# Third layer's counting in smaller steps: waits per tile, unchecked register loads, low one-hots in two buffers, count products at six places

### Which function is being tuned?

```python
def _L2_gnn_ref(node_feats, src, dst, etype, basis_w, w_comp, loop_w, bias, ...):
    W = jnp.einsum('rb,bio->rio', w_comp, basis_w)
    xW = jnp.einsum('ni,rio->nro', x, W)
    msg = xW[src, etype]
    agg = jax.ops.segment_sum(msg, dst, num_segments=N)
    h = jax.nn.relu(agg + x @ loop_w + bias)
    ...
def _L3_gnn_ref(...):                 # fourth layer: two of these
    msg_sum = jax.ops.segment_sum(x[src], dst, num_segments=n)
    ...
```

### What was edited?

- The low one-hots (`HOT_LO`) get a second buffer; all of a step's are made earlier, in the step before.
- ScalarE waits, before it takes a tile out, for the correction of a tile four or five back, where it waited for all corrections before the step. VectorE waits for each tile's take-out by itself, where it waited for the last of the step, and alternates corrections with the key one-hots of the next step; the first four come ahead of the addition of the batch.
- TensorE does the count products of a step at six places: before the weight products, in the middle of them, after them, after each unit of one-hot products, and (a sixth tile) after the placing. Before, two stood together after the weight products and the rest after the units. ScalarE takes out the first two ahead of its copy of the weight products.
- `meta_of`, with which all engines load registers in all rounds, leaves out the run-time check of the value's bounds.
- SyncE stores the table of the fourth layer's first round before it loads the first two counted blocks. In the second round the order stays.

```diff
+        HOT_LO = [at... for at in (PACK[...], SPARE[...])]
+        FREE_OF = [-5] * 5 + [-4] * 5 + [-4] * 6
...
# meta_of
                                                                 engines=[engine.engine], min_val=0, max_val=most,
+                                                                 skip_runtime_bounds_check_because="VectorE clamps what meta holds")
...
# SyncE, load_all
+                if m.n == 0:
+                    store_rows(t, f)
                 for e in range(2):
                     load(m, e, e)
-                store_rows(t, f)
+                if m.n == 1:
+                    store_rows(t, f)
...
# ScalarE, take_out
-                if n == 0 and (not isinstance(t, int) or t > 0):
-                    act.wait_ge(mx_cor, t)
+                if not isinstance(t, int) or FREE_OF[j] + t > 0:
+                    act.wait_ge(mx_cor, d * PAIR + (j + FREE_OF[j]))
                     act.sem_inc(near_passed, 1)
...
# ScalarE, step
+                    if tiles:
+                        offsets = offsets_of(act, i, tiles)
+                        for n in range(2):
+                            take_out(i, n, tiles[n], offsets)
                     if 1 <= now <= BATCHES:
                         act.wait_ge(made_ps, K)
...
                     if tiles:
-                        offsets = offsets_of(act, i, tiles)
-                        for n in range(2):
-                            take_out(i, n, tiles[n], offsets)
+                        take_out(i, 2, tiles[2], offsets)
...
-                                for at in range(2 + 2 * n, 4 if n == 0 else len(tiles)):
+                                for at in range(3 + n, 4 if n == 0 else len(tiles)):
                                     take_out(i, at, tiles[at], offsets)
...
# TensorE, step
+                    if tiles:
+                        count_tile(i, c, 0, tiles[0])
+                        if isinstance(k, int) and k == 0:
+                            count_tile(i, c, 1, tiles[1])
                     if 1 <= now <= BATCHES:
...
                         for t in range(r.rels):
                             ins = nc.tensor.matmul(PS[:, 4, 0:P], ...)
+                            if tiles and 2 * t + 2 == r.rels:
+                                count_tile(i, c, 1, tiles[1])
                         ins.then_inc(made_ps, 1)
                     if tiles:
-                        for n in range(2):
-                            count_tile(i, n, tiles[n])
+                        count_tile(i, c, 2, tiles[2])
...
                             if tiles:
-                                for at in range(2 + 2 * n, 4 if n == 0 else len(tiles)):
-                                    count_tile(i, at, tiles[at])
+                                count_tile(i, c, 3 + n, tiles[3 + n])
...
+                    for n in range(5, len(tiles)):
+                        count_tile(i, c, n, tiles[n])
...
# VectorE
+            def correct(d, c, n, offset):
+
+                j = TILES_OF[c][n]
+                dve.wait_ge(mx_out, d * PAIR + (j + 1))
+                if j == 0:
+                    dve.sem_inc(mx_cor, 1)
+                    return
+                dve.sem_inc(near_passed, 1)
+                dve.wait_ge(mx_cor, d * PAIR + j)
+                column = MADE_HALVES[:, :, :, bass.ds(offset, 1)].rearrange("p a h o -> p (a h) o")
+                dve.tensor_tensor(column, column, SIDE[:, n, :].unsqueeze(2), ALU.add).then_inc(mx_cor, 1)
...
+                    if counting and now < BATCHES:
+                        offsets = offsets_of(dve, i, TILES_OF[c]) if TILES_OF[c] else []
+                        if TILES_OF[(c + 1) % FOUR]:
+                            low_tiles(i, (c + 1) % FOUR)
+                        count_some(i, c, range(0, 4), offsets)
                     if 1 <= now <= BATCHES:
                         base, = meta_of(dve, k - 1, 1, 1)
                         dve.wait_ge(placed, K)
...
                     if counting and now < BATCHES:
-                        mine, later = TILES_OF[c], TILES_OF[(c + 1) % FOUR]
-                        if mine:
-                            offsets = offsets_of(dve, i, mine)
-                            dve.wait_ge(mx_out, i * PAIR + (mine[-1] + 1))
-                            dve.sem_inc(near_passed, 1)
-                        if later:
-                            hot_tiles(i, later, range(2))
-                        if mine:
-                            correct(i, mine, offsets)
-                        if later:
-                            hot_tiles(i, later, range(2, len(later)))
+                        count_some(i, c, range(4, HOTS), offsets)
+
+                def count_some(i, c, some, offsets):
+
+                    mine, later = TILES_OF[c], TILES_OF[(c + 1) % FOUR]
+                    for n in some:
+                        if n < len(mine):
+                            correct(i, c, n, offsets[n])
+                        if n < len(later):
+                            key_tile(i, (c + 1) % FOUR, n)
```

More of the change, by code:

```diff
@@ L203, in build @@
         LOGITS = WR[:, 3 * NL * BLOCKS // 2:5 * NL * BLOCKS // 2]
-        SPARE = sb("SPARE", [P, 8 * P + 96])
+        SPARE = sb("SPARE", [P, 8 * P + 112])
         AW = SPARE[:, 0:3 * P].bitcast(BF16).rearrange("p (b j s h) -> p b j s h", b=2, j=G, s=3)
@@ L317, in build @@
                     SPARE[:, (b - 4) * KEYS // 2:(b - 3) * KEYS // 2]).bitcast(BF16) for b in range(HOTS)]
-        HOT_LO = PACK[:, ROWB * P + 2 * KEYS:ROWB * P + 2 * KEYS + HOTS * P // 2].bitcast(BF16).rearrange("p (j n) -> p j n", j=HOTS)
         SIDE = SPARE[:, KEYS:KEYS + HOTS * NHI // 2].bitcast(BF16).rearrange("p (j h) -> p j h", j=HOTS)
+        low_at = KEYS + HOTS * NHI // 2
+        HOT_LO = [at.bitcast(BF16).rearrange("p (j n) -> p j n", j=HOTS)
+                  for at in (PACK[:, ROWB * P + 2 * KEYS:ROWB * P + 2 * KEYS + HOTS * P // 2], SPARE[:, low_at:low_at + HOTS * P // 2])]
         MADE_UP = ROOM[:, 2 * NODES_P + R8 * P:2 * NODES_P + R8 * P + COUNTED].bitcast(BF16)
@@ L586, in meta_of @@
             _, values = nc.values_load_multi_w_load_instructions(meta[0:1, bass.ds(k, 1), at:at + n].rearrange("o k m -> o (k m)"),
-                                                                 engines=[engine.engine], min_val=0, max_val=most)
+                                                                 engines=[engine.engine], min_val=0, max_val=most,
+                                                                 skip_runtime_bounds_check_because="VectorE clamps what meta holds")
             return values
@@ L992, in step @@
                     here = r.first if isinstance(i, int) else 1
+                    tiles = TILES_OF[c] if counting and now < BATCHES else range(0)
+                    if tiles:
+                        offsets = offsets_of(act, i, tiles)
+                        for n in range(2):
+                            take_out(i, n, tiles[n], offsets)
                     if 1 <= now <= BATCHES:
@@ L997, in step @@
                         act.copy(MADE[1 - b][:, :], PS[:, 4, 0:P]).then_inc(made_sb, 1)
-                    tiles = TILES_OF[c] if counting and now < BATCHES else range(0)
                     if tiles:
-                        offsets = offsets_of(act, i, tiles)
-                        for n in range(2):
-                            take_out(i, n, tiles[n], offsets)
+                        take_out(i, 2, tiles[2], offsets)
                     if now < BATCHES:
@@ L1337, in _, with count_tile @@
             pe.wait_ge(degree, 2)
-            def count_tile(d, n, j):
+            def count_tile(d, c, n, j):
                 t = d * PAIR + j
@@ L1345, in count_tile @@
                 for a in range(2):
-                    ins = nc.tensor.matmul(PS[:, 2 + a, 0:KEYS // 2], HOT_LO[:, n, :], HOT_KEY[n][:, a * KEYS // 2:(a + 1) * KEYS // 2],
+                    ins = nc.tensor.matmul(PS[:, 2 + a, 0:KEYS // 2], HOT_LO[c % 2][:, n, :], HOT_KEY[n][:, a * KEYS // 2:(a + 1) * KEYS // 2],
                                            start=True, stop=True)
@@ L1935, in _, with low_tiles, key_tile @@
             dve.reciprocal(inv_degree[:, :], inv_degree[:, :]).then_inc(degree, 1)
-            def hot_tiles(d, tiles, some):
-                n0 = d * (CYCLE * G) + tiles[0]
+            def low_tiles(d, c):
+                tiles = TILES_OF[c]
                 m = len(tiles)
[L1941 to L1954, removed]
+                dve.tensor_tensor(HOT_LO[c % 2][:, 0:m, :], mid(iota_h[:, 0:P], m),
+                                  last(lo_col[:, bass.ds(d * (CYCLE * G) + tiles[0], m)], P), ALU.is_equal)
+            def key_tile(d, c, n):
+                column = bass.ds(d * (CYCLE * G) + TILES_OF[c][n], 1)
+                dve.tensor_scalar(HOT_KEY[n], iota_h[:, :], near_col[:, column], None, ALU.is_equal).then_inc(mx_hot, 1)
+            def correct(d, c, n, offset):
[8 more added lines that the diff above has]
```

(1 more changed line is left out.)

### What does the profiler show before the change?

How to read it: one execution, slowest core, us unless ns; L and a number is a source line. 1 busy time by engine, 2 the same in 40 slices (tenths; PEclk the granted TensorE clock), 3 DMA queues, 4 the chain that set the end, 5 groups by cost and what they waited for, 6 DMA issues and landing times. The chain is left out here.

```text
span 6381.1 us, 116473 instructions
## 1 busy us (share of the span) xinstructions
PE 4386.8 (69%) x25432; PEld 3624.8 (57%) x25433; DVE 2671.0 (42%) x9398; ACT 1784.3 (28%) x5020; POOL 4172.8 (65%) x4271
## 2 busy tenths in 40 slices
PE   4488888878877785666666765565555557776776
PEld 3377777767776774555555554444444445555554
DVE  6643333333333332666666553433344352223222
ACT  0022222222222223444444353333333330001001
POOL 3067777757777773777777656555555537776777
PEclk6599999999999996555666677777777779898988
DMA  3066666642222212333333322222222224444443
GB/s 78 3 171 158 154 158 157 156 113 53 53 53 53 53 52 47 87 84 83 83 85 83 81 60 75 72 68 63 72 73 73 71 95 139 139 132 131 132 139 101
DMA packets 383128, 595.38 MB, mean 93 GB/s; under 512 B 120483, under 2 KB 289988, under 8 KB 372420
## 3 DMA queue, kind: packets, MB, share of 16 engines
q0 software_dynamic: 133120, 276.30, 16.9%
q1 hardware_dynamic: 245156, 310.79, 16.5%
q10 hardware_dynamic: 4128, 1.75, 0.1%
HBM read 519.07 MB, written 69.42 MB: 92 GB/s over the span
## 5 line engine op out<-in xcount | busy, mean ns | idle before, releaser
L1404 PE MATMUL PS<-ROOM 128*128 128x128 f32 x8320 | 1058.4, 287 | 171.9 <-ACT ROOM L1010 103.5
L1404 PEld LDWEIGHTS PS<-ROOM 128*128 128x128 f32 x8320 | 999.2, 199 | 237.4 <-ACT ROOM L1010 124.1
L839 POOL DMA_INDIRECT GB<-table,IDX x832 | 801.1, 963 | 393.6 <-issue 245.9
L1010 ACT COPY ROOM<-PS 128x512 f32<-128x512 f32 x1040 | 609.9, 586 | 890.5 <-PE PS L1418 890.1
L839 POOL DMA_INDIRECT ROOM<-table,IDX x416 | 402.7, 968 | 376.4 <-ACT IDX L986 252.2
L839 POOL DMA_INDIRECT GB<-in_x,IDX x416 | 402.9, 969 | 370.8 <-ACT IDX L986 234.7
L2058 DVE TENSOR_TENSOR ROOM<-ROOM,PS 128x128 f32 x312 | 89.6, 287 | 1121.4 <-PE PS L1429 1107.2
L811 POOL DMA_INDIRECT GB<-table,IDX x416 | 417.0, 1002 | 170.9 <-issue 125.2
L1346 PE MATMUL PS<-PACK 128*128 128x300 bf16 x624 | 186.8, 396 | 479.3 <-ACT SPARE L981 253.7
L799 POOL DMA_INDIRECT GB<-table_gat,IDX x416 | 429.1, 1032 | 127.7 <-issue 124.7
L811 POOL DMA_INDIRECT ROOM<-table,IDX x416 | 418.1, 1005 | 126.8 <-issue 125.9
(11 more groups left out here) (410 smaller groups left out, 8165.0 us busy)
## 6 DMA issues: line engine op xcount, KB each, us to landing
H<-one_over SPq DMA_DIRECT2D x416, 128.0 KB
ROOM<-one_over SPq DMA_DIRECT2D x416, 128.0 KB
neighbours<-ROOM SPq DMA_DIRECT2D x26, 1700.0 KB, 6.3
ROOM<-neighbours SPq DMA_DIRECT2D x26, 1700.0 KB
PACK<-neighbours SPq DMA_DIRECT2D x26, 1700.0 KB
ROOM<-local_row SPq DMA_DIRECT2D x104, 256.0 KB
GB<-table,IDX POOLq DMA_INDIRECT x1248, 2.5
ROOM<-table,IDX POOLq DMA_INDIRECT x832
```

Source lines behind the costliest of these rows:

```text
L839: pool.indirect_dma_start(out=r.rows[c][:, j * P:(j + 1) * P], out_offset=None, in_=r.dram[:, :], in_offset=bass.IndirectOffsetOnAxis(ap=I ...
L1010: act.copy(to.rearrange("p r (j d) -> p r j d", j=r.per), of.rearrange("p (j d r) -> p r j d", j=r.per, d=NEAR))\
L1404: ins = nc.tensor.matmul(PS[:, 4, 0:P], r.near[1 - b][:, t * P:(t + 1) * P], r.weights[:, t * P:(t + 1) * P], start=t == 0, stop=t == r.re ...
```

### What were the times without the change?

| what | value |
|---|---|
| median of 3 runs | 6375.03 us (6363.15 to 6378.08) |
| the profiled execution | 6382.97 us, span 6381.1 us |
| PE busy, whole span | 4386.8 us (69%) |
| POOL busy, whole span | 4172.8 us (65%) |
| DVE busy, whole span | 2671.0 us (42%) |
| ACT busy, whole span | 1784.3 us (28%) |

### What did the forecast say?

The prediction took a ring of waits between VectorE, ScalarE and GpSimd, not the gathers, to bound the counting. Some 210 us less there and 15 us elsewhere gave 6150 us, range 6055 to 6280.

### What happened to the run time?

New time over old: 0.9344, so faster.

The changed kernel takes 5957.12 us (median of 4 runs, 5955.1 to 5964.76) against 6376.56 us before on the same chip; the ratio is 0.9344, 95% interval 0.9322 to 0.9366, so 419 us less. The forecast was 6150 us.

What follows compares the result with a forecast made beforehand.

Steps and rivals of the forecast that it cites:

- 210 us less in the third layer's counting: Third layer's counting: a pass falls from about 54 to about 46 us, 8 us less, times 26 passes.
- the waits that the forecast wanted gone: Counting steps: VectorE 2.2 us unseen, ScalarE 3.92, GpSimd 4.60; some 5 to 6 us removed in each of three steps.
- a pass to about 46 us: Counting stage: not all removed waiting comes back, since one PSUM pair serves 16 tiles; 8 us less a pass.
- a granted clock of 0.75: TensorE in the counting: at this clock a step's own products fill most of the removed waiting time.
- the faster clock: Counting stage: a busier TensorE, granted 0.97 in the first layer's round, could carry the pass nearer to 40 us.
- 15 us in all: Outside the counting: gathers pace the first layer's rounds, so unchecked loads bring little; 15 us allowed.
- The rival of the slower side: Counting: moved products and the later addition make TensorE wait; 56 us a pass, kernel 6420 us; slower given 0.03.

### Why the prediction missed

The forecast was 6150 us, from 210 us less in the third layer's counting and 15 us elsewhere. The kernel took 5957.12 us. It went the way that was forecast, and the waits that the forecast wanted gone did go. But the floor under the counting stage was reached, which the forecast didn't count on, and two gains outside its passes were missed. A pass here is one turn of the counting loop, four batches with 32 gathers; the span became 428 us shorter, and by the landmarks of the two traces 351 us of this are in the third layer.

**Main cause.** ScalarE no longer waits for the corrections of a whole step before it takes a tile out of PSUM, and VectorE corrects each tile (adds its side column to the counts) as it comes. Before, a counting step was a ring: VectorE's corrections held ScalarE, ScalarE copied GpSimd's next indices late, and GpSimd stood for 209 of 800 us; a pass took 53.4 us. In the changed kernel GpSimd waits for no indices there and a pass is 41.2 us. That is the gathers' own pace, 1.25 us or a little more each (32 of them are 40 us). With the old waits put back into the changed kernel a pass took 46.6 us and the kernel 6125 us, 168 us more. With the run-time checks of the register loads put back the kernel took 67 us more, none of it in the counting, and with the old places of the products 20 us more. So the waits per tile are the only one of the three parts without which the counting falls off its floor. The other two together, without the waits, still give 6.8 of the 12.2 us a pass.

**The waits alone are not enough.** Put into the old kernel by themselves they gave 6196 us, with a pass of 47.5 us. The next thing in line was ScalarE's five or six register loads ahead of its first take-out of a step, in which it sat for 2.73 and 2.93 us without visible work while TensorE waited for that take-out. Leaving the bounds check out of these loads alone brought 6070 us and a pass of 41.9 us. Spreading the products over six places, with ScalarE's loads moved ahead of its copy of the weight products, brought a pass of 40.9 us with all checks in place. Either remedy comes near the gathers' limit, so the two together add next to nothing to the pace there. That is why the parts don't add up.

**The step that failed: "a pass to about 46 us".** The forecast filled each counting step with TensorE's products at a granted clock of 0.75 and with ScalarE's loads in line with them. Neither held. The loads run beside the first half of the weight products, and in the trace the product that follows the first take-out waits 0.63 and 0.67 us. And the products got shorter: the median count product took 291 ns, where it had taken 431, while the granted clock over 800 us of the counting rose from 0.73 to 0.87 (a mean of the two levels, 0.5 at 1.2 GHz and 1 at 2.4 GHz; the products took from 287 to 459 ns). The forecast had named the faster clock as something that could carry the pass nearer to 40 us, and left it out of its sum. How much each of the two gave was not measured apart. Measured, the 25.5 passes from the third batch's first gather to the last gather shrank from 1362.5 to 1049.7 us, 313 us less where the sum had 210: 103 us more than was counted.
The Trainium skill (TensorE: Matmul & The Clock Gate, What's actually happening) says that the throttled clock is the default and that activity releases it. This case's traces agree between the two kernels: 0.73 with TensorE busy for 468 of 800 us, and 0.87 with it busy for 530. They don't make busy time a measure of the clock, though: with the unchecked loads alone put into the old kernel TensorE was busy for 510 us at 0.72, and with the old waits put back into the changed one for 475 us at 0.79.

**Left out of the sum: the end of the round.** Between the last gather of the third layer and the first store of its table 74.2 us went by before and 35.9 us after, 38 us less. TensorE's last count product starts 8 us behind the last gather, where it started 41 us behind. With the products at their old places the stretch was 55.3 us, with the old waits 66.3 us and with the checks back 37.0 us, so it takes the waits and the places. The forecast multiplied passes and didn't look at what follows them.

**The step that failed: "15 us in all" outside the counting.** The forecast looked for checked loads only in the rounds that the gathers pace. The count of edges per relation at the start has no gathers and is paced by VectorE, which reads registers in each of 104 batches. It fell from 2.42 to 1.76 us a batch, 67 us in all, as VectorE's unseen waits there went from 66.4 to 0.9 us, and the first layer's second round started 80 us earlier. With the unchecked loads alone the old kernel had the same 80 us.
The first layer's second round and the second layer were judged rightly: nothing was gained there (2289.7 us before, 2298.2 after), and the 5 us of the fourth layer are within what it differs from kernel to kernel. So outside the third layer 77 us were gained where 15 were forecast. These 62 us, the 103 of the passes and the 38 of the round's end make up the 203 us by which the span fell further than the forecast's 225.

**The rival of the slower side** was that products between the weight products, and the addition of a batch behind four corrections, would hold up TensorE. It did not happen. A tile's pair of count products took 0.42 us at such a place. TensorE's waits for ScalarE in front of the count products came to 96.5 us in 800 us of the counting, against 183.0 us with the products at their old places. And it was VectorE that waited for the placed product (60 times, 87.5 us in all), while no wait of TensorE stands in front of the placing there.

### What carries over to other kernels?

Where several engines pass work around in a ring, find the floor (here the gathers' issue) and ask what comes next in line when the visible wait goes: it can be register work that was hidden inside that wait, and two remedies for it don't add up. Look for small loops elsewhere that a shared helper touches; here it was one without any gather, paced by one engine's instruction stream, that gained 67 us from cheaper register loads. Count the end of a round too: an engine that lags behind the gathers pays once more when they are over.

### What did the hardware show?

- The run-time bounds check of a register load was not cheap for an engine that was next in line. With the checks ScalarE's five or six loads ahead of a step's first take-out showed as 2.5 us of unseen wait on average (200.9 us in 80 times). Without the check 1.6 us was left in two steps of three (81.7 us in 52 times) and none that the profile shows in the third. None of this is in the busy times: ScalarE was busy for 29% of the span in both of these kernels. It shows only as idle time that waits for nothing visible.
- In the relation count VectorE took 2.42 us a batch with checked register loads and 1.76 us without, with the same visible instructions. Its unseen waits in the loop, 66.4 against 0.9 us, are the whole difference.
- A higher pace of the counting went along with a higher granted clock (0.73 to 0.87) and shorter products (431 to 291 ns), which in turn shortens what is left of the ring. How much of the gain is the clock's was not measured apart.
